# First expert blocks planned from the tokens of five steps, index moved ahead of the bias, weights centred on ScalarE

## The chip, the cores and the metric

One Trainium2 chip, one of its cores. The metric is the device time of the program in microseconds (us), the median of three runs. A profiled execution gives each engine's instructions: PE is the tensor engine (PEld its weight loads), DVE the vector engine, ACT ScalarE, POOL GpSimd, SP the engine that only issues transfers.

## The reference

Input x is 4 x 1024 tokens of width 128. An attention part (16 heads of 8, a gated linear recurrence over the tokens) adds to x; then each token goes to two of eight experts.

```python
h = _layernorm(x, axis=-1) * (1 + ca) + sa
x = x + ga * _L0_attn_ref(h, ...)
h = _layernorm(x, axis=-1) * (1 + cb) + sb
x = x + gb * _L0_ffn_ref(h, ...)
# in _L0_ffn_ref
top_w, top_idx = jax.lax.top_k(softmax(xf @ Wg + bg), 2)
for e in range(8):
    h = gelu(xf @ W1[e] + b1[e])        # 128 -> 512
    y = h @ W2[e] + b2[e]               # 512 -> 128
    out = out + cw[:, e:e + 1] * y
out = (out - mean) / sqrt(var + 1e-5) * gamma + beta
```

## The kernel before, in words

**Attention.** Eight steps (NT = 8), each of 128 tokens of all four sequences (512 tokens). Each engine has its instructions in an order written out by hand: `pe_step`, `dve_step`, `act_step`, `pool_step`, called for n = 1 to 7. Step n works on the scores and the state of n and, interleaved, on the output of q = n - 1: `add_values`, `gate_values`, first statistics, ScalarE's copy of the turned output (`evacuate_on`, L461), output projection, addition to x, second statistics, the turned x (`evacuate_x2`), router logits, choice of the two experts, `rank` (matmuls that give each token its row within its expert), `place_rows`. In step n ScalarE also takes the state updates from PSUM (`take_updates`, L452), for which the scan of the state on VectorE waits. GpSimd writes the tokens' rows into `sorted_rows` in DRAM, eight indirect transfers a step (`send_rows`, L1421), one step later. After step 7 stands the output of q = 7 once more, without a step beside it.

**Routing.** Then PE sums the counts of all tokens, VectorE makes of them the plan (L1246 to L1261): for each of NB = 72 blocks of 128 rows its expert (`ebi`) and its first row (`rbi`). ScalarE's queue writes zero rows behind each expert's last row (eight transfers, L550), takes the exponentials of the logits, and waits. VectorE centres the second layer's weights (`centre`, L1276 and L1278: 32 rows of 128 and the eight biases, row sum and subtraction, in place), so that the result has mean zero.

**Experts.** SP loads block i's rows into one of four buffers (`load_rows`, L348 to L351) once the transpose and the index of block i - 4 are done. PE's `pe_block(i)` holds the transpose of block i (L853), the first layer of i - 1 (`hidden`, 4 matmuls, each two passes: x8, L861), the second layer of i - 2 (`result`, x8, L870). VectorE's `dve_block(i)` holds `take_rows(i)` (L1295), `bias1(i - 1)` (L1300), `write_index(i - 2)` (L1288, L1290: where each row of the result goes, in one of four small tiles, which the scatter of the block four before must have left), `bias2(i - 2)` (L1305). ScalarE copies the expert's first-layer weights out of a table (`take_expert(i)`, L565) and does `gelu(i - 1)` (L570). GpSimd scatters the result to `y_rows` (L1491), and between blocks adds beta to x, eight times (`add_beta`, L1483). All engines run this as a loop of four blocks a turn; blocks 0 to 3 stand ahead of it. PSUM bank 0 and 1 take the transposes, 2 and 3 the first layer.

**Closing.** When all 72 blocks are scattered, the pairs of each token are loaded, combined, normalized, added to x and stored.

Of the kernel before, what the change touches and what calls it, by code (L numbers as in the profile page):

```python
# [44 lines left out]
NB = 2 * B * N // P + E  # L45
EPS_LN, EPS_GATE, EPS_NORM = 1e-5, 1e-8, 1e-12
# [24 lines left out]
def build(nc, x, wq_t, wk_t, wkv_t, wfu_t, wg2_spread, lnw, wo_t, wg, bg, w1, b1_t, w2, b2, gamma, beta, c_t, wmod,  # L71
          consts, out):
    ctx = ExitStack()
    with ctx:
# [57 lines left out]
        diag = sb("diag", [P, W])  # L132

# [54 lines left out]

        lgx = at(U * (E + 1))
        zs, tws, eps_of, squares_of = (at(U) for _ in range(4))  # L190
        tot8, nbk, endb, step_rows = (at(E) for _ in range(4))
        cmp32 = at(E * 32)
        ones_r = at(E)
        w2_sums, b2_sums = at(E * FC), at(E)
        ebc, ebr = at(NB * E), at(NB * E)
        ebf, rbf, ebi, rbi = (at(NB) for _ in range(4))
        xg, ye = [at(RW) for _ in range(4)], [at(P) for _ in range(4)]
        xTe = [at(P), at(P)]
        h1, ge = ([at(F), at(F)] for _ in range(2))
# [9 lines left out]
        assert base <= WORK, base  # L209
        w2s = kv[:, 0:NT // 2].rearrange("p n b w -> p (n b w)")  # L210

        def temp(j, like):
# [11 lines left out]
        names = """x_in0 x_in1 x_in2 x_in3 w_first w_rest w1_in cond_in mod_done mod_evac modt_done modt_evac csil_ready cbc_ready  # L224
# [12 lines left out]
            pair_ready square_ready varC stdC rstdC scaledC beta_added wog_ready""".split()  # L237
# [56 lines left out]
        def _(sp):  # L294
# [34 lines left out]
            for n in range(2, NT):  # L329
                if n == 6:  # L330
                    sp.wait_ge(S("vp_ready"), NT // 2)
                    sp.wait_ge(S("kd_ready"), NT)
                    sp.dma_start(w2s.rearrange("p (e c d) -> p e c d", e=E, c=FC), w2.rearrange("e (c p) d -> p e c d", p=P)).then_inc(S("w2_in"), 16)
                load_decays(n)
            sp.wait_ge(S("inter_done"), 6)
# [3 lines left out]
            sp.dma_start(table[:, :, F + FC:EW], b2.partition_broadcast(P)).then_inc(S("w1_in"), 16)  # L339
# [29 lines left out]
        def _(act):  # L369
# [120 lines left out]

            def act_step(n, A=True, more=True, main=True):
# [52 lines left out]
            act_step(NT, more=False, main=False)  # L544


            act.wait_ge(S("end_ready"), 1)
            for e in range(E):
                row = act.value_load(end_row[0:1, e:e + 1], min_val=0, max_val=E * CAP - P)
                act.dma_start(sorted_rows[bass.ds(row, P), :], zero_rows[:, :]).then_inc(S("rows_zeroed"), 16)  # L550

            act.wait_ge(S("logits_shifted"), 2)
            nc.scalar.activation(lgx, lgx, ACT.Exp).then_inc(S("exp_ready"), 1)
            act.wait_ge(S("eb_ready"), 1)
            act.wait_ge(S("w1_in"), 16 * 3)
            act.wait_ge(S("centred"), 1)
# [14 lines left out]

            take_expert(0, 0)
            take_expert(1, 1)
            gelu(0, 0)
            for i in range(2, 4):
                take_expert(i, i)
                gelu(i - 1, (i - 1) % 2)
            with act.Fori(1, NB // 4) as j:
# [3 lines left out]
            gelu(NB - 1, 1)  # L582

# [25 lines left out]
        def _(pe):  # L609
# [155 lines left out]

            def rank(q):
                pe.wait_ge(S("hot_ready"), q + 1)
                wait(pe, S("counted"), q)
                wait(pe, S("logits_ready"), q + 1)
                hot, dst = oh[q % 2], ps[0][:, W // 2:W // 2 + B * E]  # L770
# [782 lines left out]
```

## Time and profile before

| | before |
|---|---|
| median of 3 runs | 460.42 us (459.33 to 461.85) |
| profiled execution: its own time | 461.38 us |
| profiled execution: span | 459.4 us |
| busy: PE, PEld, DVE | 314.5, 255.9, 348.6 us |
| busy: ACT, POOL | 231.7, 232.3 us |
| mean granted clock of PE | 0.807 |

The span goes from the first to the last instruction; the execution's own time is 1.98 us longer. The profiled execution lies 0.96 us above the median. Busy shares are means over stages that differ, so the stages have to be read one by one. The rows in a section below come from the page, from windows, from the timeline and from the chain of waits. In the timeline `x8` means eight instructions merged, `[0.69 <-issue]` that the engine stood idle for 0.69 us and what ended it.

### The profile page before, as it was taken

What the parts mean: (1) busy time and instruction counts of PE and PEld (TensorE: products, weight loads), DVE (VectorE), ACT (ScalarE), POOL (GpSimd) and SP (SyncE); (2) the same over time, 40 slices, a digit from 0 to 9 for tenths busy, and PEclk for the clock granted to TensorE, in tenths of its full rate; (3) what the DMA queues carried; (4) which work ended last, traced back from release to release, by engine and by line L of the source; (5) the groups of instructions that cost most, each with busy time, mean ns of one, the idle gap of its engine ahead of it and who ended that gap; (6) DMA issues with size and microseconds to landing.
All of it is one profiled execution on the core that took longest, in us unless ns stands there. A gap on an engine that the chain in (4) does not pass through costs nothing.

```text
span 459.4 us, 16261 instructions
## 1 busy us (share of the span) xinstructions
PE 314.5 (68%) x5548; PEld 255.9 (56%) x5549; DVE 348.6 (76%) x1108; ACT 231.7 (50%) x479; POOL 232.3 (51%) x218
## 2 busy tenths in 40 slices
PE   0898987657667587586305888888889988984000
PEld 0555645445454455464204788788788888884000
DVE  4499789999999999986597666666656665653497
ACT  1275684465564546633204555555556565652441
POOL 2139730247887878877871554555544444443000
PEclk9999997577585655756555999999999999998555
DMA  7901600213318344700121121121111212110944
GB/s 203 184 1 37 160 14 26 70 45 91 118 43 225 112 116 135 252 27 27 49 83 34 54 57 52 48 58 50 52 53 55 58 52 58 55 58 20 317 114 103
DMA packets 42499, 38.62 MB, mean 84 GB/s; under 512 B 9789, under 2 KB 35904, under 8 KB 42448
## 3 DMA queue, kind: packets, MB, share of 16 engines
q1 hardware_dynamic: 32464, 25.28, 21.2%
q0 software_dynamic: 4352, 8.47, 5.7%
q10 hardware_dynamic: 5632, 4.17, 3.2%
q8 instruction: 35, 0.57, 0.5%
q14 instruction: 16, 0.13, 0.1%
HBM read 25.75 MB, written 12.67 MB: 84 GB/s over the span
## 4 chain that ended last, share of the span: by engine, by line
DMA 16%; PE 15%; DVE 12%; issue 11%; POOL 4%; SPq 1%; DVEq 1%; ACTq 0%; ACT 0%; POOLq 0%
DMA work<-sorted_rows 14%; PE ps L861 9%; POOL sorted_rows L1421 4%; PE ps L853 3%; DVE work L1290 2%; DVE work L1355 2%; DMA qk<-y_rows 2%; DVE work L1288 2%; DVE work L1337 1%; PE ps4x L870 1%; PE ps L719 1%; PE ps4x L731 1%; DVE work L1300 1%; DVE work L1043 1%; DVE xs L1358 1%
## 5 line engine op out<-in xcount | busy, mean ns | idle before, releaser
L1491 POOL DMA_INDIRECT y_rows<-work x72 | 70.9, 985 | 98.0 <-DVE work L1305 93.0
L1421 POOL DMA_INDIRECT sorted_rows<-h2x,pos x64 | 72.9, 1139 | 26.9 <-issue 16.8
L861 PE MATMUL ps<-work,gz 128*128 128x128 f32 x576 | 81.2, 285 | 0.2 <-issue 0.2
L1300 DVE TENSOR_TENSOR work<-ps,gz 128x512 f32<-128x512 f32 x72 | 49.7, 690 | 40.4 <-PE ps L861 40.4
L870 PE MATMUL ps4x<-kv,work 128*128 x576 | 77.3, 277 | 0.6 <-ACT work L570 0.6
L570 ACT ACTIVATE work<-work 128x512 f32<-128x512 f32 x72 | 45.4, 630 | 60.4 <-DVE work L1300 38.3
L861 PEld LDWEIGHTS ps<-work,gz 128*128 128x128 f32 x576 | 71.5, 195 | 2.5 <-issue 0.3
L870 PEld LDWEIGHTS ps4x<-kv,work 128*128 128x128 f32 x576 | 70.2, 192 | 1.0 <-issue 0.8
L565 ACT ACTIVATE gz<-qk 128x644 f32 x72 | 53.2, 740 | 16.0 <-issue 13.6
L853 PE MATMUL ps<-ct,work 128*128 128x128 f32 x72 | 22.1, 307 | 35.0 <-DMA work<-sorted_rows 35.0
L1028 DVE TENSOR_TENSOR_SCAN work<-work,diag 128x512 f32<-128x512 f32 x32 | 44.6, 1398 | 0.0
L1295 DVE COPY work<-ps 128x128 f32<-128x128 f32 x72 | 20.6, 286 | 19.8 <-PE ps L853 19.4
L853 PEld LDWEIGHTS ps<-ct,work 128*128 128x128 f32 x72 | 10.3, 143 | 42.0 <-issue 30.9
L719 PE MATMUL ps<-work 128*32 128x32 f32 x1024 | 17.5, 237 | 8.6 <-issue 8.5
L434 ACT ACTIVATE work<-work,ct 128x512 f32<-128x512 f32 x32 | 20.5, 711 | 3.8 <-DVE mod L1211 2.6
L1305 DVE TENSOR_TENSOR work<-ps4x,gz 128x128 f32<-128x128 f32 x72 | 20.5, 285 | 1.3 <-PE ps4x L870 1.2
L1043 DVE TENSOR_TENSOR work<-work,ps4x 128x512 f32<-128x512 f32 x32 | 21.4, 668 | 0.1
L421 ACT ACTIVATE work<-qk,ct 128x512 f32<-128x512 f32 x32 | 21.4, 724 | 0.0
L1405 POOL TENSOR_TENSOR work<-kv,work 128x256 f32<-128x256 f32 x16 | 11.8, 735 | 18.6 <-DVE work L1028 12.5
L719 PEld LDWEIGHTS ps<-work 128*32 128x32 f32 x1024 | 15.4, 149 | 10.3 <-issue 9.7
L452 ACT ACTIVATE work<-ps,ct 128x128 f32<-128x128 f32 x32 | 10.1, 480 | 20.7 <-PE ps L690 20.7
L707 PE MATMUL ps4x<-work,qk 32*32 32x128 f32 x1024 | 20.4, 362 | 0.0
(204 smaller groups left out, 637.8 us busy)
## 6 DMA issues: line engine op xcount, KB each, us to landing
work<-a_rows SPq DMA_DIRECT2D x64, 128.0 KB, 2.6
work<-sorted_rows SPq DMA_DIRECT2D x72, 65.0 KB, 1.8
qk<-in_w SPq DMA_DIRECT2D x1, 2048.0 KB
out_x<-xs SPq DMA_DIRECT2D x30, 64.0 KB, 1.8
y_rows<-work POOLq DMA_INDIRECT x72, 2.3
xs<-in_x SPq DMA_DIRECT2D x4, 256.0 KB, 8.5
sorted_rows<-h2x,pos POOLq DMA_INDIRECT x64
qk<-y_rows SPq DMA_DIRECT2D x2, 512.0 KB, 10.4
```

The costliest lines, as they stand in the source:

```text
L421: last = nc.scalar.activation(Qx[m][:, h * W:(h + 1) * W], step_view(qT, n), ACT.Copy, scale=CA["head_of"][:, h:h + 1])
L565: nc.scalar.activation(w1e[m], wtab[:, bass.ds(e * EW, EW)], ACT.Copy).then_inc(S("w1e_ready"), 1)
L570: nc.scalar.activation(ge[m], h1[m], ACT.Gelu).then_inc(S("gelu_ready"), 1)
L719: last = nc.tensor.matmul(dst, ab[n % 2 * B + b][:, h * C:(h + 1) * C], v[:, :, (h % HG) * HD:(h % HG + 1) * HD], start=True, stop=True)
L853: nc.tensor.transpose(ps[m][:, 0:P], xg[m4][:, 0:P], ident).then_inc(S("Tx_done"), 1)
L861: last = nc.tensor.matmul(ps[2 + m][:, c * P:(c + 1) * P], w1e[m4][:, c * P:(c + 1) * P], xTe[m], start=True, stop=True)
L870: last = nc.tensor.matmul(ps[4 + m][:, 0:P], ge[m][:, c * P:(c + 1) * P], w2s[:, bass.ds(e * F + c * P, P)], start=(c == 0), stop=(c == FC ...
L1028: nc.vector.tensor_tensor_scan(ab[t % 8], ab[t % 8], diag[:, :], 0.0, ALU.mult, ALU.add).then_inc(S("E_ready"), 1)
L1043: nc.vector.tensor_tensor(e, e, rowbank[:, :, 0:P], ALU.mult).then_inc(S("P_ready"), 1)
L1300: V.tensor_tensor(h1[m].rearrange("p (c t) -> p c t", c=FC), ps[2 + m][:, :].rearrange("p (c t) -> p c t", c=FC), w1e[m4][:, F:F + FC].uns ...
L1421: nc.gpsimd.indirect_dma_start(sorted_rows, bass.IndirectOffsetOnAxis(ap=pos[q % 2][:, k * B + b:k * B + b + 1], axis=0), h2x[q % 2][:, b, ...
L1491: nc.gpsimd.indirect_dma_start(y_rows, bass.IndirectOffsetOnAxis(ap=idy[m].bitcast(I32), axis=0), ye[m], None, bounds_check=bound, oob_is_ ...
```

## The change

1. **A plan in two parts.** The counts after five steps (SEEN = 5, 5120 rows, that is 40 blocks) give at least 32 blocks that are full whatever follows (NB1 = 32). Their plan is made in step 7 on VectorE; SP, ScalarE and PE then begin on blocks 0 to 31, interleaved with the output of q = 7. The other 40 blocks are planned between blocks 3 and 9, from all counts. The zero rows are written by SP, four after block 15's load and four after block 23's. GpSimd interleaves the last eight `send_rows` with the scatters of blocks 0 to 7.
2. **Index ahead of the bias.** `dve_block(i)` is now `take_rows(i)`, `write_index(i - 1)`, `bias1(i - 1)`, `bias2(i - 2)`.
3. **Centring on ScalarE.** Row means by 32 + 8 activations with an accumulator output, and 32 + 8 activations that add them, in steps 3 and 5 to 7. The load of the second layer's weights goes from ahead of step 6's decays to ahead of step 5's; the second bias is loaded by itself after step 2's decays.
4. Exponentials and `gate_weights` come after the last block. The transposes go to PSUM banks 6 and 7, the first layer to 3 and 1; buffers in SBUF are placed so that they overlap nothing that is still in use.

```diff
+SEEN = 5
+NB1 = 8 * SEEN // 4 * 4 - E
@@ SP
-                if n == 6:
+                if n == 5:
                     sp.wait_ge(S("vp_ready"), NT // 2)
                     sp.wait_ge(S("kd_ready"), NT)
                     sp.dma_start(w2s..., w2...).then_inc(S("w2_in"), 16)
                 load_decays(n)
+                if n == 2:
+                    sp.dma_start(b2_flat, b2....partition_broadcast(P)).then_inc(S("b2_in"), 16)
...
-                sp.wait_ge(S(f"rows_out{m}"), 16 * 2 * U // 2)
-            sp.wait_ge(S("rows_zeroed"), 16 * (E + 1))
+                sp.wait_ge(S(f"rows_out{m}"), 16 * 2 * B * ((SEEN + 1 - m) // 2))
+            sp.wait_ge(S("PV_done"), NT - 1)
             sp.wait_ge(S("eb_ready"), 1)
...
-            with sp.Fori(1, NB // 4) as j:
+            with sp.Fori(1, 4) as j:
...
+            sp.wait_ge(S("end_ready"), 1)
+            clear_ends(0, E // 2)
+            with sp.Fori(4, 6) as j:
...
+            clear_ends(E // 2, E)
+            with sp.Fori(6, NB1 // 4) as j:
...
+            sp.wait_ge(S("eb_ready"), 2)
+            with sp.Fori(NB1 // 4, NB // 4) as j:
@@ ACT
+            def output_means(lo, hi):
+                for r in range(lo, hi):
+                    nc.scalar.activation(gz_flat[...], w2s[:, r * P:(r + 1) * P], ACT.Copy, scale=-1.0 / D,
+                                         accum_out=means[:, r:r + 1]).then_inc(S("row_sums"), 1)
+            def centre_outputs(lo, hi):
+                act.wait_ge(S("row_sums"), E + hi)
+                for r in range(lo, hi):
+                    v = w2s[:, r * P:(r + 1) * P]
+                    nc.scalar.activation(v, v, ACT.Identity, bias=means[:, r:r + 1]).then_inc(S("centred"), 1)
             def act_step(n, A=True, more=True, main=True):
                 if A: evacuate_on(n - 1)
                 if A: deviation_AB(n - 1, 0, "A")
                 if more: spread_q(n + 1, 0, 2)
+                if n == 5:
+                    act.wait_ge(S("w2_in"), 16)
+                    output_means(0, 8)
+                if n == 6: output_means(16, 24)
+                if n == 7: centre_outputs(4, 18)
                 if main: take_updates(n)
                 if A: evacuate_x2(n - 1)
                 if more: spread_q(n + 1, 2, 4)
                 if A: deviation_AB(n - 1, 1, "B")
+                if n == 7: centre_outputs(18, 26)
                 if A: scale_B(n - 1)
...
                 if A: send_codes(n - 1)
+                if n == 3: bias_means()
+                if n == 5:
+                    output_means(8, 16)
+                    act.wait_ge(S("row_sums"), E + 16)
+                if n == 6:
+                    output_means(24, 32)
+                    centre_outputs(0, 4)
+                if n == 7:
+                    centre_outputs(26, 32)
+                    centre_biases()
...
+            q = NT - 1
             take_expert(0, 0)
             take_expert(1, 1)
+            evacuate_on(q)
+            deviation_AB(q, 0, "A")
+            take_expert(2, 2)
+            evacuate_x2(q)
+            deviation_AB(q, 1, "B")
             gelu(0, 0)
+            scale_B(q)
+            gelu(1, 1)
+            send_codes(q)
+            take_expert(3, 3)
+            gelu(2, 0)
...
@@ PE
+            q = NT - 1
+            turn_on(q)
             turn_rows(0, 0, 0)
             turn_rows(1, 0, 1)
+            output_projection(q)
             hidden(0, 0, 0)
+            turn_x2(q)
+            router(q)
             pe_block(2, 0, 2)
+            rank(q)
             pe_block(3, 0, 3)
+            for m in range(4):
+                pe_block(4 + m, 1, m)
+                if m == 1:
...
+                    total(ps[0][:, 0:E]).then_inc(S("total_done"), 1)
@@ DVE
             def dve_step(n, more=True):
...
+                if not more: seen_counts()
...
+                if not more: full_blocks()
                 weigh(n, 2)
...
+                if not more: compare_blocks(0, NB1)
                 factors_B(q)
...
                 take_state_terms(n)
+                if not more: keep_blocks(0, NB1, CA["block_row"][:, 0:NB1])
...
-            def centre(t, sums, k):
...
                 take_rows(i, m % 2)
+                write_index(i - 1, j - (m < 1), (m - 1) % 4)
                 bias1(i - 1, (m - 1) % 2, (m - 1) % 4)
-                write_index(i - 2, j - (m < 2), (m - 2) % 4)
                 bias2(i - 2, (m - 2) % 4)
...
+            dve_block(2, 0, 2)
+            place_rows(q)
+            dve_block(3, 0, 3)
+            blocks_used()
+            for m in range(4):
+                dve_block(4 + m, 1, m)
+                if m == 1: rest_of_blocks()
+                if m == 2: rest_of_rows()
+                if m == 3: compare_blocks(NB1, NB)
+            dve_block(8, 2, 0)
+            keep_blocks(NB1, NB, row_at[:, NB1:])
+            dve_block(9, 2, 1)
+            shift_logits()
@@ POOL
-            modulate2(NT - 1)
-            count(NT - 1)
-            for k in range(2):
-                send_rows(NT - 1, k)
+            count(NT - 1)
+            modulate2(NT - 1)
+            for i in range(2 * B):
+                scatter(i, i % 4)
+                send_rows(NT - 1, i // B, i % B, i % B + 1)
```

`full_blocks` is two fills, a comparison and a sum of 256 elements and two small operations; `compare_blocks` one comparison and one product of 8 elements a block; `keep_blocks` two sums of the same and three small operations; `blocks_used` seven, `rest_of_rows` three small operations; `rest_of_blocks` a copy, an addition and the comparison and sum of 256.

## Rows read from the trace of the kernel before

**Rows 1.** The page's part 4: the chain that ended last, shares of the span by line.

```profile
DMA work<-sorted_rows 14%; PE ps L861 9%; POOL sorted_rows L1421 4%; PE ps L853 3%; DVE work L1290 2%; DVE work L1355 2%; DMA qk<-y_rows 2%; DVE work L1288 2%; DVE work L1337 1%; PE ps4x L870 1%; PE ps L719 1%; PE ps4x L731 1%; DVE work L1300 1%; DVE work L1043 1%; DVE xs L1358 1%
```

**Rows 2.** Windows view, two stretches: busy us (count) per engine, PE clock, DMA share, GB/s.

```profile
230.00:240.00 10.00, 0.36 (x8) 0.27 (x8) 9.33 (x18) 0.00 (x0) 7.69 (x7) 0.50 0.27 81
...
260.00:300.00 40.00, 34.45 (x280) 32.18 (x279) 25.79 (x81) 21.98 (x33) 21.53 (x21) 1.00 0.19 53
```

**Rows 3.** Timeline around the routing, all engines: start us, us, engine, line, operation.

```profile
214.91 0.69 DVE L1057 TENSOR_TENSOR work<-work,ps 128x512 f32<-128x512 f32 x1 [2.31 <-PE ps L719]
...
217.62 0.60 ACT L461 ACTIVATE work<-ps 128x512 f32<-128x512 f32 x1 [6.07 <-PE ps L739]
...
226.39 0.21 PE L782 MATMUL ps<-oh,beforeb 128*128 128x32 bf16 x2
...
230.60 0.42 DVE L1247 TENSOR_TENSOR work<-work,ct 128x256 f32<-128x256 f32 x1
...
239.34 0.96 POOL L1421 DMA_INDIRECT sorted_rows<-h2x,pos  x1 [0.30 <-issue]
240.60 0.96 POOL L1421 DMA_INDIRECT sorted_rows<-h2x,pos  x1 [0.30 <-issue]
...
242.56 4.42 DVE L1278 SCALAR_TENSOR_TENSOR kv<-work,kv 128x4096 f32<-128x4096 f32 x1
...
245.97 0.44 PE L853 MATMUL ps<-ct,work 128*128 128x128 f32 x1 [15.61 <-DMA work<-sorted_rows]
...
247.34 2.05 PE L861 MATMUL ps<-work,gz 128*128 128x128 f32 x8
```

**Rows 4.** Chain of waits, in order of time, 340 to 345 us: start us, us, what.

```profile
340.52 1.80 DMA work<-sorted_rows
...
342.55 0.32 PE ps L853
...
344.90 0.17 DVE work L1290
```

**Rows 5.** Timeline of PE's weight loads, 380 to 398 us: the transposes that open blocks.

```profile
388.55 0.14 PEld L853 LDWEIGHTS ps<-ct,work 128*128 128x128 f32 x1 [0.69 <-issue]
...
390.55 0.14 PEld L853 LDWEIGHTS ps<-ct,work 128*128 128x128 f32 x1
...
393.10 0.14 PEld L853 LDWEIGHTS ps<-ct,work 128*128 128x128 f32 x1 [0.51 <-DMA work<-sorted_rows]
...
397.73 0.14 PEld L853 LDWEIGHTS ps<-ct,work 128*128 128x128 f32 x1 [0.70 <-issue]
```

**Rows 6.** Timeline of PE: the transposes of block 12 and of block 71.

```profile
274.49 0.32 PE L853 MATMUL ps<-ct,work 128*128 128x128 f32 x1 [1.14 <-DMA work<-sorted_rows]
...
413.63 0.27 PE L853 MATMUL ps<-ct,work 128*128 128x128 f32 x1
```

**Rows 7.** Timeline of ACT at the start and in step 7, then in the closing stage.

```profile
199.71 0.60 ACT L461 ACTIVATE work<-ps 128x512 f32<-128x512 f32 x1 [2.87 <-PE ps L739]
...
205.61 1.27 ACT L452 ACTIVATE work<-ps,ct 128x128 f32<-128x128 f32 x4 [4.30 <-PE ps L690]
...
209.61 1.65 ACT L474 ACTIVATE work<-xs,work 128x128 f32<-128x128 f32 x4 [1.86 <-DVE work L1104]
...
431.24 0.26 ACT L591 ACTIVATE ps4x<-work 128x128 f32<-128x128 f32 x1
...
431.53 0.26 ACT L591 ACTIVATE ps4x<-work 128x128 f32<-128x128 f32 x1
```

**Rows 8.** The page's part 5 and part 6: ScalarE's weight copies; scatters of the results.

```profile
L565 ACT ACTIVATE gz<-qk 128x644 f32 x72 | 53.2, 740 | 16.0 <-issue 13.6
...
y_rows<-work POOLq DMA_INDIRECT x72, 2.3
```

**Rows 9.** Timeline, 329 to 332 us, GpSimd and VectorE.

```profile
329.85 1.31 POOL L1483 TENSOR_TENSOR xs<-xs,work 128x512 f32 x1
...
330.37 0.82 DVE L1290 SCALAR_TENSOR_TENSOR work<-work 128x1 int32<-128x1 f32 x1
```

More of the change, by code:

```diff
@@ L132, in build @@
         diag = sb("diag", [P, W])
+        means = sb("means", [P, E * FC + E])
         st = sb("st", [P, U, 6])
@@ L543, in _ @@
                 act_step(n, more=n < NT - 1)
[L544 to L553, printed above, removed]
             act.wait_ge(S("eb_ready"), 1)
-            act.wait_ge(S("w1_in"), 16 * 3)
-            act.wait_ge(S("centred"), 1)
+            act.wait_ge(S("w1_in"), 16 * 2)
+            act.wait_ge(S("centred"), E * FC + E)
             def expert(i):
@@ L570, in gelu @@
                 nc.scalar.activation(ge[m], h1[m], ACT.Gelu).then_inc(S("gelu_ready"), 1)
+            q = NT - 1
             take_expert(0, 0)
             take_expert(1, 1)
-            gelu(0, 0)
[L575 to L578, printed above, removed]
+            evacuate_on(q)
[3 more added lines that the diff above has]
+            deviation_AB(q, 1, "B")
+            gelu(0, 0)
+            scale_B(q)
[3 more added lines that the diff above has]
+            gelu(2, 0)
+            with act.Fori(1, NB1 // 4) as j:
+                for m in range(4):
+                    take_expert(j * 4 + m, m)
+                    gelu(j * 4 + m - 1, (m - 1) % 2)
+            act.wait_ge(S("eb_ready"), 2)
+            with act.Fori(NB1 // 4, NB // 4) as j:
                 for m in range(4):
@@ L764, in router, with total @@
                 last.then_inc(S("router_done"), 1)
+            def total(dst):
+                for a in range(2 * B):
+                    last = nc.tensor.matmul(dst, onesb[:, :], macc[:, a * E:(a + 1) * E], start=a == 0, stop=a == 2 * B - 1)
+                return last
             def rank(q):
@@ L828, in _ @@
                 pe_step(n)
-            turn_on(NT - 1)
-            output_projection(NT - 1)
-            turn_x2(NT - 1)
-            router(NT - 1)
-            rank(NT - 1)
-            pe.wait_ge(S("counted"), NT)
-            pe.wait_ge(S("rank_picked"), NT)
-            for a in range(2 * B):
-                last = nc.tensor.matmul(ps[0][:, 0:E], onesb[:, :], macc[:, a * E:(a + 1) * E], start=a == 0, stop=a == 2 * B - 1)
-            last.then_inc(S("total_done"), 1)
             pe.wait_ge(S("eb_ready"), 1)
             pe.wait_ge(S("w2_in"), 16)
+            turned = (ps[6], ps[7])
+            hidden_of = (ps[3], ps[1])
             def expert(i):
@@ L1148, in place_rows, with then, count_blocks @@
                 nc.vector.tensor_copy(pos[m][:, :], pos_f[:, :]).then_inc(S("pos_ready"), 1)
+            steps = [0]
+            V = nc.vector
+            i32 = lambda t: t.bitcast(I32)
+            def then(ins):
+                steps[0] += 1
+                ins.then_inc(S("route_step"), 1)
+                dve.wait_ge(S("route_step"), steps[0])
+            def count_blocks(out):
+                then(V.tensor_tensor(cmp32.rearrange("p (e k) -> p e k", e=E), tot8.unsqueeze(2).to_broadcast([P, E, 32]),
+                                     CA["start_iota"].unsqueeze(1).to_broadcast([P, E, 32]), ALU.is_gt))
+                then(V.tensor_reduce(out, cmp32.rearrange("p (e k) -> p e k", e=E), AX, ALU.add))
@@ new lines, in rest_of_blocks, with rest_of_rows @@
+            def rest_of_blocks():
+                dve.wait_ge(S("total_done"), 1)
+                then(V.tensor_copy(tot8, ps[0][:, 0:E]))
+                V.tensor_tensor(end_row[:, :], tot8, CA["expert_base"], ALU.add).then_inc(S("end_ready"), 1)
+                count_blocks(nbk)
+            def rest_of_rows():
+                then(V.tensor_tensor(nbk, nbk, used9[:, 0:E], ALU.subtract))
+                then(V.tensor_tensor_scan(endb, ones_r, nbk, 0.0, ALU.mult, ALU.add))
+                then(V.scalar_tensor_tensor(out=step_rows, in0=nbk, scalar=-float(P), in1=turn8, op0=ALU.mult, op1=ALU.add))
```

192 lines of the change are left out of this document (113 added, 79 removed).

## The prediction

> **What bounds the kernel now.** I went from the chain of waits to the stages in which its links lie, then to what ends each engine's idle time there. The chain's largest line is not an engine but the load of an expert block's rows, 14% of the span, with the first layer's matmuls next and the sending of the rows on GpSimd at 4% [rows 1]. Two stages matter.
>
> The first is the hand-over from attention to experts. Attention's last step ends where VectorE takes its values at 214.91, the first block is transposed at 245.97, 31 us later [rows 3]. Between 230 and 240 PE is busy for 0.36 us of 10, at the lower of its two clock levels (0.50, 1.2 GHz), while VectorE and GpSimd fill the time [rows 2]. GpSimd sends the last rows until 240.60, one each 1.26 us, and VectorE's centring of the second layer runs until 246.98 (242.56 + 4.42) [rows 3]. So the rows end the wait, and centring ends a few us behind: taking away only one of the two would give little.
>
> The second is the loop of 72 blocks. Counted from the first, block 12's transpose is at 274.49; from there to block 71's at 413.63 the loop takes 139.1 us for 59 blocks, 2.36 each [rows 6]. PE is busy for 34.45 of 40 us at full clock [rows 2], so it isn't PE alone. The chain shows what else: load of rows issued at 340.52, 1.80 long, transpose at 342.55, then first layer, bias, and only then the index (L1290) at 344.90, for which the next load stands ready [rows 4]. A buffer comes free too late. The weight loads give the size: of four blocks that take 9.18 us, the third waits 0.51 for the load, the first 0.69 for issue, and this 0.69 returns every fourth block [rows 5]. It is the turn of the loop on PE's own queue. Two blocks that follow without a wait are 2.00 apart [rows 5].
>
> **The change, part by part.**
>
> *Centring in attention.* ScalarE gets 40 means and 40 additions. A mean (activation and reading of the accumulator) repeats each 0.29 us [rows 7]; eight in a place are 2.3. An addition has no row of its own. Four activations of that shape with a scale and a bias per partition took 1.65, 0.39 from start to start (less the last one's length, some 0.48); the accumulating ones bound it from below at 0.29 less their reading, some 0.20. I take 0.39, the same function with the same kind of operand. Up to step 6 the places fit into ScalarE's waits. I add 1.2 at the end of step 6, where eight means and four additions (3.9) meet ScalarE's wait of 2.87 for the next turned output [rows 7]. In step 7 fourteen additions are 5.5 before `take_updates`, whose wait was 4.30 [rows 7]; the state scan is behind it. With the 1.2 passed on, PE's update itself is later, so not all of it counts: attention ends 2.0 later (0.8 to 3). The plan's operations on VectorE in step 7 (some 0.42 for 256 elements [rows 3], about 4.5 in all by their sizes) stand where `decay_rows` stood in earlier steps, and where VectorE waits for PE; I cost them at 0.3, and at 1.5 if that wait is gone. The load of the second-layer weights moves by one step on SP's queue ahead of decays that wait for PE anyway: nothing, 1 us at most.
>
> *The last output threaded with the first blocks.* ScalarE reached L461 of q = 7 at 217.62 [rows 3]. Now 22 additions (8.6), and two weight copies of 0.74 [rows 8], stand ahead of it. ScalarE had been idle for 6.07 before it, since 211.55 [rows 3]: 211.55 + 8.6 + 1.5 + 1.2 from step 6 gives 222.8, 5 us later. From this copy to the end of `rank` at 226.60 took 9.0 before [rows 3]; now the first layer of block 0 and all three parts of block 2 stand between, at the low clock, where one layer is 2.05 [rows 3]: 12.4. So block 3 starts at 235.2. The rows themselves are no wait: the first plan is there at about 216.7, a load and its issue 3 us later.
>
> From block 3 to block 12, nine blocks: 9 x 2.13 (below) = 19.2; two still at the low clock add 2.0 each, 4.0; VectorE makes the rest of the plan in between, some 7 us of small operations chained by waits, of which half falls into its free time: 3.5. Block 12 is transposed at 235.2 + 26.7 = 261.9, against 274.49: **12.6 us gained**. GpSimd's pairs of scatter and send are 2.5 each, under these 3.0 a block, so they hide; had the blocks been faster, index and scatter tile would meet there.
>
> *The loop.* The index of i - 1 now follows `take_rows(i)`, so the buffer comes free about 2.5 us sooner, against waits of 0.51: the load's wait goes. Left is 9.18 - 0.51 = 8.67 for four, 2.17 each [rows 5], and 2.00 if the turn also vanished. Between 260 and 300 some 16.5 blocks ran (280 matmuls, 17 a block), so VectorE's 25.79 us busy are 1.6 a block, ScalarE's 21.98 and GpSimd's 21.53 are 1.3 [rows 2], all under that. I take 2.13, near the upper end, since nothing in the change touches the turn. 59 x (2.36 - 2.13) = **13.6 us gained**.
>
> *What the index now holds up.* While GpSimd adds beta (1.31), VectorE's index took 0.82 instead of 0.17 [rows 4, 9]. It stood behind the bias; now the bias, the gelu and PE's second layer wait for it. Eight times 0.65 is 5.2 at most, nothing at least; I take 1, because PE's turn of 0.69 gives that time back in the same four blocks. The Trainium skill (SBUF — State Buffer, "Who interferes with whom") says that the port pair which VectorE and GpSimd share is an exclusive lock for a whole instruction; that agrees with the 0.82, and by its rule a full 1.31 could be lost each time, which would make this term 10.5. I go by the row.
>
> *Zero rows on SP.* Four writes between loads, near 1 us each, against a lead of some 2 us for a load: 0.5 lost twice, 1.0 (0 to 4).
>
> *Closing.* The exponentials and four small operations move behind the last block. The last scatter takes 2.3 to land [rows 8] and pair loads follow: hidden by these.
>
> **The sum.** Profiled execution 461.38 - 12.6 - 13.6 + 1 + 1 = 437.2. It lay 0.96 above the median, so 436.2 on the scale of the median; I say 436. A measurement of this kernel can tell 0.5% (2.3 us) from no change.
>
> **Rivals.**
>
> *A. The turn hides too.* With PE the only bound, its queue could run ahead over the turn: 2.00 a block, 59 x 0.36 = 21.2. If VectorE's plan also hides fully, block 12 is 3.5 earlier and the two small costs go: 461.4 - 16.1 - 21.2 = 424.1, **423**. For it: 2.00 between neighbours. Against: the 0.69 is equal each time, whatever the load did.
>
> *B. Another wait replaces the load.* The index needs the tile of the scatter four blocks before, ahead of the bias now. A result is ready about 2.4 into its slot (the slot and the second bias), the scatter starts at most 1.26 later, GpSimd's pace [rows 3], and lands after 2.3 [rows 8], together 6.0; the index that needs the tile comes three slots on and 0.7 into its own, 7.1: some 1 us early. If it isn't, the rate stays 2.36 and only the head start is left: 461.4 - 12.6 + 1 = 449.8, **449**.
>
> *C. No head start.* If ScalarE's 80 operations, or the strict order of PE's queue, hold the blocks until the last output is through, block 12 comes at 274.5 as before, though blocks nominally begin at 220: 461.4 - 13.6 + 2 = 449.8, **449**. Against: 9 us of slack would have to be wrong.
>
> *D. Slower: PE's clock.* Blocks now begin in a stage where PE waits often. Before, it stood at 0.50 until the blocks ran densely, then at 1.00 [rows 2]. A block at the low clock has two layers of 2.05, 4.2 in all, 2.1 more. If the clock stays low, the gain of 25.2 is used up after 12 blocks beyond my two; if it stays low until beta is added (block 40), that is 35 blocks, 74 us: **510**. Against: PE was 86% busy at 2.36 a block and is denser at 2.13. The Trainium skill (TensorE: Matmul & The Clock Gate, "What's actually happening") has it that throttled is the default and activity releases it; so a thinly busy start stays slow, and a dense loop cannot.
>
> **How the numbers follow.** Forecast 0.50, A 0.22, B 0.17, C 0.06, D 0.05. The range goes from just under A to just above B and C, 422 to 450; it leaves out D and part of A. Unknown costs (attention 0.8 to 3, port 0 to 5, zero rows 0 to 4) lie inside. All but D, and a sliver for costs that add up, are faster by over 2.3 us: 0.93; same 0.02; slower 0.05.
>
> **What would show it.** Attention ends near 217; ScalarE's L461 copy of q = 7 near 223; block 12's transpose near 262; from there 2.13 a block, waits of PE only at the turn and none for the load of rows; index rows of 0.8 beside beta; clock at 1.00 from block 5 on. It is wrong if the transposes wait for rows, if the bias waits behind an index that waits for a scatter, or if block 12 comes after 270.

## The result and the profile after

The changed kernel takes 434.99 us (median of 4 runs, 434.00 to 436.23) against 459.88 us for the kernel before in the same comparison (four runs each): ratio 0.9454 (0.9426 to 0.9482), 24.9 us faster. 436 was predicted. The profiled execution took 436.23 us by its own time, span 434.3, mean granted clock 0.832.

From the page of the kernel after: part 1 (busy time), part 4 by line (answers to [rows 1]), then lines of parts 5 and 6 ([rows 8]).

```profile
PE 311.5 (72%) x5556; PEld 253.8 (58%) x5557; DVE 345.1 (79%) x1125; ACT 254.2 (59%) x599; POOL 230.8 (53%) x218
...
PE ps L937 13%; PE ps4x L946 12%; POOL sorted_rows L1558 5%; PE ps4x L929 3%; DVE work L1492 2%; DMA qk<-y_rows 2%; DVE work L1474 2%; DMA y_rows<-work 1%; DVE work L1135 1%; POOL h2x L1551 1%; PE ps4x L811 1%; POOL y_rows L1614 1%; DMA work<-sorted_rows 1%; PE ps L799 1%; DVE work L1160 1%
...
L630 ACT ACTIVATE gz<-qk 128x644 f32 x72 | 53.2, 740 | 13.3 <-issue 7.6
...
y_rows<-work POOLq DMA_INDIRECT x72, 2.3
```

The load of rows has gone from 14% of the chain to 1%, and the two layers on PE now lead it. The number and length of ScalarE's weight copies and the scatter's landing are as before.

Windows view of after (busy us and count per engine, PE clock, DMA share, GB/s), to be held against [rows 2].

```profile
230.00:240.00 10.00, 8.22 (x83) 7.43 (x81) 8.14 (x28) 4.91 (x10) 7.30 (x8) 1.00 0.18 49
260.00:300.00 40.00, 36.40 (x295) 33.85 (x294) 28.73 (x92) 24.33 (x36) 23.29 (x22) 1.00 0.25 70
...
340.00:370.00 30.00, 28.00 (x229) 26.21 (x228) 20.69 (x68) 18.80 (x28) 13.13 (x14) 1.00 0.19 53
```

From 230 to 240 PE was nearly idle at clock 0.50; now it is busy for 8.22 us of 10 at 1.00. In the loop it is busy for 91 to 93%, against 86%, and so not yet the only bound.

Timeline of after from step 7 to block 3, the answer to [rows 3, 7]. L526 are the means, L541 and L546 the additions, L819 the turned output of q = 7, L929 the transpose that opens a block, L493 the copy, L870 the end of `rank`, L937 the first layer.

```profile
196.89 0.29 ACT L526 ACTIVATE gz<-kv 128x128 f32<-128x128 f32 x1
...
202.12 4.19 ACT L541 ACTIVATE kv<-kv,means 128x128 f32<-128x128 f32 x14
...
217.89 1.08 PE L819 MATMUL ps<-ct,work 128*128 128x128 f32 x4 [1.36 <-DVE work L1156]
...
219.25 0.48 PE L929 MATMUL ps4x<-ct,work 128*128 128x128 f32 x1 [0.28 <-DMA work<-sorted_rows]
...
219.75 0.58 ACT L493 ACTIVATE work<-ps 128x512 f32<-128x512 f32 x1
...
222.51 2.08 PE L937 MATMUL ps<-work,gz 128*128 128x128 f32 x8
...
230.91 0.20 PE L870 MATMUL ps<-oh,beforeb 128*128 128x32 bf16 x2
...
231.21 0.30 PE L929 MATMUL ps4x<-ct,work 128*128 128x128 f32 x1
...
231.35 1.11 PE L937 MATMUL ps<-work,gz 128*128 128x128 f32 x8
```

Fourteen additions take 4.19 us, one each 0.30. The turned output of q = 7 starts at 217.89. In the kernel before it started at 216.47 (timeline of PE, before), so attention ends 1.4 us later:

```profile
216.47 1.12 PE L739 MATMUL ps<-ct,work 128*128 128x128 f32 x4 [1.04 <-DVE work L1064]
```

Block 0 follows at 219.25 instead of 245.97, and block 3 at 231.21. A first layer takes 2.08 us at 222.51 and 1.11 at 231.35; the granted clock is 0.50 from 228 to 230 and 0.98 from 230 to 232. So the clock has left its lower level when block 3 opens.

Timeline of PE, after: transposes of block 12, 14, 15 and 71 (L929), and the one second layer that waited long (L946) ([rows 6]).

```profile
254.55 0.32 PE L929 MATMUL ps4x<-ct,work 128*128 128x128 f32 x1
...
258.88 0.30 PE L929 MATMUL ps4x<-ct,work 128*128 128x128 f32 x1
...
261.54 1.15 PE L946 MATMUL ps4x<-kv,work 128*128 x8 [1.29 <-ACT work L635]
262.85 0.30 PE L929 MATMUL ps4x<-ct,work 128*128 128x128 f32 x1 [0.15 <-issue]
...
388.70 0.27 PE L929 MATMUL ps4x<-ct,work 128*128 128x128 f32 x1
```

Block 12 comes at 254.55 against 274.49, 19.9 us earlier. From there to block 71 it is 134.15 us for 59 blocks, 2.27 each against 2.36: 5.0 us. That makes 24.9; what stands behind block 71 is equal (span less its start: 45.6 after, 45.8 before).

PE's weight loads of four blocks late in the loop ([rows 5]), where nothing but PE's queue is in the way.

```profile
355.30 0.14 PEld L929 LDWEIGHTS ps4x<-ct,work 128*128 128x128 f32 x1 [0.68 <-issue]
...
357.31 0.14 PEld L929 LDWEIGHTS ps4x<-ct,work 128*128 128x128 f32 x1
...
359.61 0.14 PEld L929 LDWEIGHTS ps4x<-ct,work 128*128 128x128 f32 x1 [0.26 <-issue]
...
361.62 0.15 PEld L929 LDWEIGHTS ps4x<-ct,work 128*128 128x128 f32 x1
...
364.30 0.14 PEld L929 LDWEIGHTS ps4x<-ct,work 128*128 128x128 f32 x1 [0.70 <-issue]
```

The 0.51 for the load is gone from the third block, but 0.26 for issue stands in its place; 0.68 to 0.70 stays at the first. Four blocks take 9.0, not 8.67.

The chain of waits of after ([rows 4]) at the one place in the loop where PE waits for rows, block 24, behind SP's second four zero rows:

```profile
281.38 1.79 DMA work<-sorted_rows
...
283.29 0.32 PE ps4x L929
283.62 1.05 PE ps L937 x8
```

The wait before 283.29 is 0.73 us. Later in the loop the chain goes from layer to layer on PE, with 0.50 for issue at each turn (354.81 to 355.31 for one).

### The profile page after: what moved, and what is told of

The parts are those of the page before. It is cut to its first block, busy times and chain, and to the rows that moved or that the text cites. A ratio compares the mean times of both kernels' runs of the same rounds, so it can differ in the third digit from the quotient of the medians.

```text
span 434.3 us, 16380 instructions
## 1 busy us (share of the span) xinstructions
PE 311.5 (72%) x5556; PEld 253.8 (58%) x5557; DVE 345.1 (79%) x1125; ACT 254.2 (59%) x599; POOL 230.8 (53%) x218
## 4 chain that ended last, share of the span: by engine, by line
PE 31%; issue 14%; DVE 12%; POOL 9%; DMA 4%; SPq 2%; ACT 1%; ACTq 1%; POOLq 0%; DVEq 0%
PE ps L937 13%; PE ps4x L946 12%; POOL sorted_rows L1558 5%; PE ps4x L929 3%; DVE work L1492 2%; DMA qk<-y_rows 2%; DVE work L1474 2%; DMA y_rows<-work 1%; DVE work L1135 1%; POOL h2x L1551 1%; PE ps4x L811 1%; POOL y_rows L1614 1%; DMA work<-sorted_rows 1%; PE ps L799 1%; DVE work L1160 1%
## 5 line engine op out<-in xcount | busy, mean ns | idle before, releaser
L1558 POOL DMA_INDIRECT sorted_rows<-h2x,pos x64 | 71.3, 1114 | 27.0 <-issue 16.2
L937 PE MATMUL ps<-work,gz 128*128 128x128 f32 x576 | 81.3, 285 | 0.3 <-issue 0.3
L946 PE MATMUL ps4x<-kv,work 128*128 x576 | 78.0, 279 | 4.2 <-ACT work L635 4.1
L937 PEld LDWEIGHTS ps<-work,gz 128*128 128x128 f32 x576 | 71.4, 195 | 4.1 <-issue 0.8
L946 PEld LDWEIGHTS ps4x<-kv,work 128*128 128x128 f32 x576 | 70.5, 193 | 5.4 <-issue 5.4
L1417 DVE TENSOR_TENSOR work<-ps4x,gz 128x128 f32<-128x128 f32 x72 | 21.0, 291 | 15.7 <-PE ps4x L946 13.8
L1407 DVE COPY work<-ps4x 128x128 f32<-128x128 f32 x72 | 20.6, 286 | 12.1 <-PE ps4x L929 10.2
L929 PE MATMUL ps4x<-ct,work 128*128 128x128 f32 x72 | 21.6, 300 | 10.7 <-issue 7.2
L1542 POOL TENSOR_TENSOR work<-kv,work 128x256 f32<-128x256 f32 x16 | 11.7, 734 | 18.4 <-DVE work L1120 12.4
L759 PEld LDWEIGHTS ps4x<-onebf 128*32 128x32 bf16 x40 | 3.9, 97 | 29.6 <-DVE work L1135 24.4
L506 ACT ACTIVATE work<-xs,work 128x128 f32<-128x128 f32 x32 | 13.2, 483 | 12.9 <-issue 8.0
L929 PEld LDWEIGHTS ps4x<-ct,work 128*128 128x128 f32 x72 | 10.3, 143 | 17.5 <-issue 16.0
```

Of the source, the lines that this page charges most:

```text
L929: nc.tensor.transpose(turned[m][:, 0:P], xg[m4][:, 0:P], ident).then_inc(S("Tx_done"), 1)
L937: last = nc.tensor.matmul(hidden_of[m][:, c * P:(c + 1) * P], w1e[m4][:, c * P:(c + 1) * P], xTe[m], start=True, stop=True)
L946: last = nc.tensor.matmul(ps[4 + m][:, 0:P], ge[m][:, c * P:(c + 1) * P], w2s[:, bass.ds(e * F + c * P, P)], start=(c == 0), stop=(c == FC ...
L1558: nc.gpsimd.indirect_dma_start(sorted_rows, bass.IndirectOffsetOnAxis(ap=pos[q % 2][:, k * B + b:k * B + b + 1], axis=0), h2x[q % 2][:, b, ...
```

## The experiments

Block times below are starts of transposes in each profile; a rate is (block 71 - block 12) / 59. A single profile scatters: block 3, up to which `e10_lookup_mid` and `e11_turn8_lookup_mid` hold the same instructions, opens at 229.33 in one and at 232.70 in the other, and block 12 at 251.99 and 255.22. So differences of 1 or 2 us are read from medians alone.

| kernel | median us | ratio (95%) | block 12 | block 71 | us a block |
|---|---|---|---|---|---|
| before | 459.88 | 1 | 274.49 | 413.63 | 2.36 |
| after | 434.99 | 0.9454 (0.9426, 0.9482) | 254.55 | 388.70 | 2.27 |
| e1_index_last | 449.11 | 0.9768 (0.9723, 0.9814) | 252.46 | 401.84 | 2.53 |
| e2_index_only | 452.64 | 0.9829 (0.9797, 0.9861) | 272.56 | 405.12 | 2.25 |
| e3_centre_only | 460.99 | 1.0009 (0.999, 1.0028) | 274.27 | 413.81 | 2.37 |
| e5_turn8 | 430.46 | 0.9333 (0.9281, 0.9384) | 252.64 | 383.47 | 2.22 |
| e6_no_centring | 434.91 | 0.9471 (0.9434, 0.9507) | 252.82 | 385.83 | 2.25 |
| e7_turn8_index8 | 430.57 | 0.9365 (0.931, 0.9421) | 254.73 | 384.69 | 2.20 |
| e8_pe_no_lookup | 418.39 | 0.9116 (0.9079, 0.9154) | 250.81 | 371.11 | 2.04 |
| e9_late_index_zero_act | 441.13 | 0.9581 (0.9543, 0.962) | 252.69 | 394.66 | 2.41 |
| e10_lookup_mid | 421.22 | 0.9153 (0.9113, 0.9192) | 251.99 | 373.54 | 2.06 |
| e11_turn8_lookup_mid | 420.55 | 0.9124 (0.9087, 0.9162) | 255.22 | 376.68 | 2.06 |
| e12_all | 419.75 | 0.9125 (0.9085, 0.9165) | 251.40 | 372.30 | 2.05 |
| e13_before_lookup_mid | 460.72 | 1.001 (0.9981, 1.0039) | 275.33 | 415.10 | 2.37 |

### The parts by themselves

**After, with the index back behind the bias.**

```diff
                 take_rows(i, m % 2)
-                write_index(i - 1, j - (m < 1), (m - 1) % 4)
                 bias1(i - 1, (m - 1) % 2, (m - 1) % 4)
+                write_index(i - 2, j - (m < 2), (m - 2) % 4)
                 bias2(i - 2, (m - 2) % 4)
```

> The changed kernel with the index of a block back behind the bias (one block later, as before); the rest of the change stays. Theory (the index ahead takes away the wait for the load of rows in the loop): four blocks go from 9.0 us to what they took before, 9.75 beside the adding of beta and 9.2 after it; seven such groups and eight such groups make 5.3 + 1.6 = 6.9 us more, less 1 to 3 us in blocks 5 to 15, where the index now waits for a scatter ahead of the bias. Expected 439 to 442 us against 435. Rival 1 (the whole gain is the earlier start, the order of the index is worth nothing): 435. Rival 2 (the wait for the scatter costs more than the earlier buffer gives): under 434.

449.11: the index is worth 14.1 us in the changed kernel, more than any of these expected. Timeline of PE in this kernel, blocks 15 and 16, then 23 and 24:

```profile
259.04 0.27 PE L929 MATMUL ps4x<-ct,work 128*128 128x128 f32 x1
...
265.10 0.33 PE L929 MATMUL ps4x<-ct,work 128*128 128x128 f32 x1 [3.93 <-DMA work<-sorted_rows]
...
283.15 0.27 PE L929 MATMUL ps4x<-ct,work 128*128 128x128 f32 x1
...
288.99 0.33 PE L929 MATMUL ps4x<-ct,work 128*128 128x128 f32 x1 [3.77 <-DMA work<-sorted_rows]
```

The rows are waited for again all along the loop, and two waits of 3.93 and 3.77 stand where SP writes its zero rows, four after the load of block 15, four after that of block 23. With the load issued late there is no lead left to hide four writes.

**The kernel before, with the index ahead alone** (the reverse edit of the one above).

> The kernel before with the index ahead of the bias and nothing else. Theory: the loop goes from 9.75 and 9.2 us for four blocks to 9.0: ten groups of 0.75 and eight of 0.2 are 9 us less, 451 us against 460. If the two parts of the change don't help each other, this and the earlier start add up to the whole. Rival (the waits only move, to the scatter or to PE): 458 to 460. My prediction had 13.6 us for the loop; 446 would say that it was right for the kernel before.

452.64, 7.3 us from the index alone. Its blocks come 9.0 us per four both beside beta and after it, where the kernel before has 9.8 and 9.2. So the gain lies mostly where GpSimd adds beta, and the 13.6 us that the prediction gave the loop are not there in this kernel either.

**The zero rows off SP.** The kernel with the late index again, but ScalarE's queue writes one zero row after each of blocks 16 to 23.

```diff
# SP
-            clear_ends(0, E // 2)
...
-            clear_ends(E // 2, E)
# ACT
+            for i in range(16, 24):
+                take_expert(i, i % 4)
+                gelu(i - 1, (i - 1) % 2)
+                clear_end(i - 16)
```

> The changed kernel with the index behind the bias, as in the run before that put it back (449.1 us), and the eight zero rows issued by ScalarE's queue, one after each of blocks 16 to 23, instead of by SP in two fours. Theory (of the 14.1 us that the late index cost, the two fours on SP are 7 to 8: they stood 3.8 to 3.9 us in the waits of blocks 16 and 24, where the earlier buffer has a lead that hides all but 0.7): 441 to 443 us. Rival (the zero rows are not it, and the loop is slower for another reason): 447 to 449. Rival (ScalarE pays for them): 445.

441.13: 8.0 of the 14.1 us come back. That is why the parts give more together than one by one. The change without its index gives 10.9 (459.96 - 449.11; the early start with the centring on ScalarE), the index alone 7.3, together 18.2, and both at once 24.9. The early start brings SP's zero rows into the loop, and the early index gives the lead that hides most of them.

**Centring.** First the kernel before with ScalarE's centring alone, then the kernel after without the centring of the second layer's weights (the mean over the 128 outputs that they bring is then not taken away).

```diff
# e3, in before: ACT
+                if n == 6: output_means(16, 24)
+                if n == 7: centre_outputs(4, 18)
...
# DVE
-            centre(wtab.rearrange("p (e w) -> p e w", e=E)[:, :, F + FC:EW], b2_sums, 0)
...
-            centre(w2s.rearrange("p (r d) -> p r d", d=D), w2_sums, 1)
# e6, in after: ACT, the bodies of output_means and centre_outputs
-                for r in range(lo, hi):
...
+                pass
```

> The kernel before with the weights centred by ScalarE in steps 3 and 5 to 7, the second bias loaded by itself, the second-layer weights loaded one step earlier, and nothing else. Theory (the rows that GpSimd sends end the wait for the first block, centring ended about 1 us behind them): gain of 0 to 2 us from the first second-layer results, cost of 0 to 2 us in attention, 459 to 461 us. Rival (centring on VectorE held the start up by its whole 11 us): 450. Rival (the additions on ScalarE in step 7 delay the state scan): 462 to 463.

> The changed kernel without the centring of the second layer's weights (32 means and 32 additions left out, those of the bias stay; the mean of the result is then not taken away, so that part of the computation is missing). It measures what the 64 operations cost in their new places, at most. By my prediction attention ends 2.0 us sooner and ScalarE comes 3 to 5 us sooner to the first copy of the last output: 430 to 432 us against 435. By the trace after (attention ends where it did, the scheduled waits cover nearly all of it, ScalarE is 0.9 to 2 us late at the hand-over): 433 to 434.5. Rival (they cost nothing at all): 435.

460.99 and 434.91. Alone, it moves block 0 only from 245.97 to 245.90, with rows still what PE waits for; this is what the prediction said of taking away one of the two. In the changed kernel its 64 activations of the layer's weights cost nothing that the medians show (434.91 against 434.99).

### The turn of the loop, or the reading ahead of it

**Eight blocks a turn instead of four**, on all engines that loop over blocks (SP only from block 32 on).

```diff
-            with pe.Fori(2, NB1 // 4) as j:
-                for m in range(4):
-                    pe_block(j * 4 + m, j, m)
+            turns(pe, 2, NB1 // 4, turn, 2)
```

> The changed kernel with eight blocks in a turn of every engine's loop instead of four (SP's only from block 32 on), else the same instructions in the same order. Theory (PE stands 0.69 us at each turn because of the turn itself): every second one of some 15 turns goes, 7 to 8 x 0.6 = 4 to 5 us less, 430 to 431 us, and 0.69 us is seen once in eight blocks. If the 0.28 us in the middle of a turn belongs to the turn too, 2 us more are gone, 428. Rival (the gap is a wait for data that only happens to fall there, or other work takes its place): 434 to 435 with the same pace of 2.25 us.

430.46, as expected, 4.5 us less. PE's weight loads that open blocks, in this kernel:

```profile
333.23 0.14 PEld L942 LDWEIGHTS ps4x<-ct,work 128*128 128x128 f32 x1 [0.70 <-issue]
...
337.66 0.14 PEld L942 LDWEIGHTS ps4x<-ct,work 128*128 128x128 f32 x1 [0.29 <-issue]
...
341.89 0.14 PEld L942 LDWEIGHTS ps4x<-ct,work 128*128 128x128 f32 x1 [0.25 <-issue]
...
346.10 0.14 PEld L942 LDWEIGHTS ps4x<-ct,work 128*128 128x128 f32 x1 [0.21 <-issue]
...
350.96 0.14 PEld L942 LDWEIGHTS ps4x<-ct,work 128*128 128x128 f32 x1 [0.88 <-issue]
```

The long idle time (0.70, 0.88) now stands once in eight blocks, so the turn has a share in it. But where a turn was taken out, at 341.89, 0.25 is left, and 0.29 and 0.21 stand at the second blocks beside it. Something that each block does costs as well.

**The same with eight index tiles**, so that no index waits for the scatter of four blocks before; the wait for the scatter moves to the second bias, whose tile it guards.

```diff
-        idy = [at(1) for _ in range(4)]
+        idy = [at(1) for _ in range(8)]
```

> The changed kernel with eight blocks a turn (430.5 us by itself) and eight index tiles instead of four; the wait for the scatter four blocks before moves from the index, ahead of the bias, to the second bias, whose tile it guards. Theory (in blocks 5 to 15 GpSimd sends rows and results in turns, and the index, which now stands ahead of the bias, waited 1.8 to 2.3 us for a scatter once): 1.5 to 3 us less, 428 to 429. Rival (the same wait comes back at the second bias): 430.5. In the loop behind block 20 no difference is expected.

430.57, no gain. In the kernel after the index of one block did wait (DVE's timeline, after):

```profile
259.64 0.21 DVE L1400 TENSOR_SCALAR work<-work 128x1 f32<-128x1 f32 x1 [2.30 <-DMA y_rows<-work]
```

That held up the gelu and the second layer at 261.54 (1.29 us, above). In this experiment no index waited for a scatter and block 15 came 2.08 after its predecessor, but the time was not lower. Its profile has block 2 1.0 us later than the one of `e5_turn8` (227.68 against 226.72) and a wait of 0.54 for rows at block 16. Whether one hides the other is not decided.

**PE does not read the expert.** `pe_block` takes m as the expert of the block instead of the number in `ebi`, so the second layer's weights are not those of the plan; all else is done.

```diff
             def pe_block(i, j, m):
-                e = expert(i - 2)
+                e = m
                 turn_rows(i, j, m)
```

> The changed kernel, in which PE doesn't read the number of a block's expert from memory but takes expert m for the block m of a turn (a wrong second layer: the choice of the expert is left out of it). It tells what PE's gaps are, 0.69 us at the turn and 0.28 us two blocks on. If the reading is part of them, the 0.28 goes and the 0.69 shrinks to 0.3 to 0.4: 0.5 to 0.7 us a turn, 7 to 10 us less, 425 to 428. If they belong to the turn and the run of instructions alone: 434 to 435.

418.39, 16.6 us less, and 6.6 below the lower end of what was expected. PE's weight loads that open blocks, in this kernel:

```profile
320.34 0.14 PEld L929 LDWEIGHTS ps4x<-ct,work 128*128 128x128 f32 x1
...
322.38 0.14 PEld L929 LDWEIGHTS ps4x<-ct,work 128*128 128x128 f32 x1
...
324.28 0.15 PEld L929 LDWEIGHTS ps4x<-ct,work 128*128 128x128 f32 x1
```

Most stand 1.90 apart, about one in four 2.0 or more, and none has an idle time ahead of it, though the turn is still four blocks. So without the reading neither the long idle time nor the short one is seen.

**The reading moved.** All is computed; PE reads the expert between the first and the second layer.

```diff
             def pe_block(i, j, m):
-                e = expert(i - 2)
                 turn_rows(i, j, m)
                 hidden(i - 1, (m - 1) % 2, (m - 1) % 4)
+                e = expert(i - 2)
                 result(i - 2, m % 2, e)
```

> The changed kernel with PE's reading of the block's expert moved: it stood at the head of a block, ahead of the transpose, and now stands between the first and the second layer, in the place where PE's queue waits for the gelu anyway. Nothing else is changed. Theory (the gaps of 0.69 and 0.28 us, which vanished with the 16.6 us when the reading and the addresses that depend on it were left out, come because the queue reads and only then issues the transpose): most of it is to be had without leaving anything out, 2.0 to 2.1 us a block instead of 2.25, 9 to 14 us less, 421 to 426 us. Rival (the four address computations between the matmuls of the second layer are the cost, the reading is not): 433 to 435. Rival (the reading now delays the second layer by as much): 435 or more.

421.22, 13.8 us less than the kernel after by one line. In the text of both kernels the addresses that are computed from the number stand at the matmuls of the second layer, and only the reading has moved, so it is the place of the reading that counts. Weight loads as above, then the windows view:

```profile
320.20 0.14 PEld L929 LDWEIGHTS ps4x<-ct,work 128*128 128x128 f32 x1
...
322.48 0.14 PEld L929 LDWEIGHTS ps4x<-ct,work 128*128 128x128 f32 x1
...
324.51 0.14 PEld L929 LDWEIGHTS ps4x<-ct,work 128*128 128x128 f32 x1
...
326.41 0.14 PEld L929 LDWEIGHTS ps4x<-ct,work 128*128 128x128 f32 x1
...
328.31 0.14 PEld L929 LDWEIGHTS ps4x<-ct,work 128*128 128x128 f32 x1
```

```profile
340.00:370.00 30.00, 30.00 (x262) 29.47 (x261) 22.98 (x77) 20.69 (x31) 15.72 (x16) 1.00 0.23 64
```

Four blocks take 8.1, and PE is busy for 30.00 of 30 us.

**The reading moved and eight blocks a turn.**

```diff
+            turns(pe, 2, NB1 // 4, turn, 2)
...
                 hidden(i - 1, (m - 1) % 2, (m - 1) % 4)
+                e = expert(i - 2)
```

> The same with eight blocks a turn (which alone gave 430.5 us). If both remove the same gap, the turn of the loop costs nothing once the reading is out of its way, and this is equal to the run beside it within 1 us; if the turn costs by itself, 2 to 4 us less than that run.

420.55, equal to the former within what can be told (the intervals of the two ratios overlap). With the reading out of the way the turn costs nothing that is seen.

**All of it**: the reading moved, zero rows on ScalarE's queue, eight index tiles and eight blocks a turn on VectorE and GpSimd.

```diff
+                e = expert(i - 2)
...
+                clear_end(i - 16)
...
+        idy = [at(1) for _ in range(8)]
```

> The kernel with the reading of the expert between the layers (421.2 us), and two waits more taken away: the zero rows are issued by ScalarE's queue, one after each of blocks 16 to 23 (SP's four cost PE 1.60 us at block 24), and VectorE has eight index tiles with the wait for the scatter moved to the second bias (block 15 came 4.3 us after block 14); VectorE's and GpSimd's loops have eight blocks a turn for that. Theory (each of these waits is on the path): 418 to 419.5 us. Rival (the early blocks are paced by GpSimd, which sends rows and results in turns, and the wait only comes back one block later): 420 to 421.5. Rival (ScalarE's eight transfers cost it gelus in time): over 422.

419.75 (419.35 to 420.74), between what the theory (419.5 at most) and its first rival (420 at least) said, so these two are not decided. It and the two kernels ahead of it are faster than both the kernel before and the kernel after; among the three nothing can be told apart.

**The kernel before with the reading moved**, the same one line.

> The kernel before, unchanged but for PE's reading of the expert, which stands between the two layers instead of ahead of the transpose. Theory (there the transpose waits for the load of rows almost as long as for the reading; only at a turn, where the rows were there 0.2 us before it began, is something to be had, and the load's chain takes the rest): 18 turns x 0.2 = 3 to 4 us less, 456 to 457.5 us. Rival (the reading delays the whole chain of load, transpose, bias, index): 450. Rival (hidden altogether): 460.

460.72, no gain, as the rival had it. Chain of waits of this kernel:

```profile
383.46 1.79 DMA work<-sorted_rows
...
385.29 0.33 PE ps L853
385.62 1.01 PE ps L861 x8
...
387.50 0.17 DVE work L1290
...
387.89 1.85 DMA work<-sorted_rows
```

From the load at 383.46 over transpose, first layer and index to the next load at 387.89 it is 4.43 us for two blocks (4.74 for the two ahead of them), and that chain runs from turn to turn: 9.14 for four blocks (380.72 to 389.86). PE's readings allow 9.0, as the kernel with the index ahead shows. So behind beta the kernel before had two limits of nearly one size; there, taking away either by itself moves almost nothing (four blocks take 9.0 with the index ahead, 9.2 with the reading moved and with neither).

## Why the prediction was right, and where its sizes were off

**What held.** The load's wait is gone from the loop but for one place (0.73 us, block 24), block 0 opens 27 us earlier, attention ends later by 1.4 (2.0 said), rows are waited for at the start by 0.28 and 0.51 us, at blocks 0 and 1, the closing is unchanged, centring hides. Slower (D) did not come near. What did not hold is the reading of PE's idle time in the loop, and the sizes of both large terms.

**Head start, 12.6 said, 19.9 measured.** Block 3 opened at 231.21 instead of 235.2. ScalarE's copy of q = 7 came at 219.75, not 222.8; 2.0 of these 3.1 us are 22 additions that repeat each 0.30 and not 0.39. From the copy to the end of `rank` it took 11.4, not 12.4. The nine blocks to block 12 took 23.3, not 26.7. The term of 4.0 for two blocks at the lower clock was not spent behind block 3: its first layer already took 1.11. The trace of the kernel before had this too, a layer of 1.11 us in block 3 (timeline of PE, before):

```profile
252.21 1.11 PE L861 MATMUL ps<-work,gz 128*128 128x128 f32 x8
```

The Trainium skill (TensorE: Matmul & The Clock Gate, "What's actually happening") has the throttle released by activity. The trace agrees: PE worked through projections, logits and parts of three blocks up to the end of `rank`, where before it had next to nothing to do from 226.60 to 245.97, and was at 1.00 from 232 on, where before it was at 0.50 up to 250. How the gain splits between head and loop rests on one profile each; the profile of `e6_no_centring`, a kernel of the same median, has 21.7 and 6.1 where this one has 19.9 and 5.0. By either, both terms missed the same way.

**The loop, 13.6 said, 5.0 measured.** This is the step that failed: 2.13 a block was said, and 2.27 came. [Rows 5] were read as "the turn of the loop on PE's own queue" beside a wait of 0.51 for the load, and 8.67 for four blocks was what this left; 9.0 was measured. First, a second piece of 0.26 at the third block had lain under the 0.51 of the load, so removing the load's wait gave 0.25 there. Second, the 0.69 is not the turn by itself. It vanishes with the reading of the expert, at the head of `pe_block`, taken out or moved, at an unchanged turn, and a turn of eight changes nothing once the reading is moved. It is not the reading by itself either: with the reading in place, 0.25 is left where a turn is taken out. The two come together at the block that opens a turn, and neither is seen once the reading stands between the layers. Why the reading shows at every second block and not at each is open.

**Small costs, 2.0 said.** Zero rows cost 0.73 at block 24. Without the early index they cost 8.0 (449.11 against 441.13): the lead of some 2 us against which the prediction set them is there only because the index comes early, so this term hung on the other part of the change. The index beside beta cost nothing that can be seen: fours of blocks take 9.0 beside beta and behind it. Timeline of after around one such place ([rows 9]):

```profile
307.59 1.31 POOL L1628 TENSOR_TENSOR xs<-xs,work 128x512 f32 x1
...
308.12 0.28 DVE L1407 COPY work<-ps4x 128x128 f32<-128x128 f32 x1
308.31 0.20 DVE L1400 TENSOR_SCALAR work<-work 128x1 f32<-128x1 f32 x1
...
308.55 0.38 DVE L1402 SCALAR_TENSOR_TENSOR work<-work 128x1 int32<-128x1 f32 x1
```

The index's second operation (L1402, two inputs from SBUF) takes 0.38 instead of 0.16 and ends at 308.93, where GpSimd's ends (307.59 + 1.31 = 308.90). At all eight places it ends within 0.03 us of it, and [rows 9] show the same, 331.19 and 331.16. So it lasts until beta is done and loses only what is left of it: here 0.22, over the eight places 1.7 us of VectorE's time. The Trainium skill (SBUF — State Buffer, "Who interferes with whom") adds that a VectorE instruction with two inputs from SBUF contends with a GpSimd one that reads SBUF, and that one with at most one such input, outside the modes that use two ports, does not. The trace agrees: the copy from PSUM (0.28) and L1400 with one tensor input (0.20) keep their length beside the same beta.

**Rival B**, an index that waits for a scatter and holds up the bias, which the prediction had named as a sign of being wrong, was true once, at 259.64, 2.30 us on VectorE and 1.29 on PE, and not again. **Rival A** (2.00 a block) did not come with this change; the runs with the reading moved reach 2.05 to 2.06.

**The sum.** 7.3 too little at the head and 8.6 too much in the loop; and the 2.0 of small costs fall away as terms, since the measured 5.0 of the loop holds what they cost: 437.2 - 7.3 + 8.6 - 2.0 = 436.5, against 436.23 of the profiled execution. That 436 came so near to 434.99 is luck: two errors of 7 and 9 us that cancel.

## What to carry to other kernels

When a wait that is to be removed stands in a row of blocks with other idle time, look at what else would have made that block late, since a smaller wait lies hidden under it. An idle time "for issue" at the turn of a loop need not be the turn alone: look for register reads at the head of the body, and try them at a place where the queue waits for other data anyway. Before a part is judged by itself, ask which other queue needs the lead that it gives: here the index was worth 7.3 us in one kernel and 14.1 in the other.

## What the runs showed of the hardware that was not expected

- With PE's reading of one number ahead of the first matmul of a block, its weight loads stand idle for 0.7 us at the block that opens a turn and for 0.26 two blocks on; with the same reading between two layers of 8 matmuls each, none of this is seen, and the kernel of 72 blocks takes 13.8 us less.
- With PE busy for 30.00 of 30 us (262 matmuls), a block of 17 matmuls takes 1.95 us, where [rows 5] had been taken to say that 2.00 is the floor.
- An addition of a mean per partition on ScalarE (128 x 128) repeats each 0.30 us, the same as a mean with its reading of the accumulator (0.29).
